# Operands of a graph-attention edge stage move from SBUF to free columns of PSUM banks

**Trace summary.** The page is one execution under the profiler, slowest core; times in us unless marked ns, Lnnn a source line. Parts: engine busy times, 40 slices in busy tenths (PEclk is TensorE's granted clock), DMA queues, the critical chain, the costliest instruction groups (busy, mean ns, idle before and its releaser), DMA issues. The chain is left out here.

```text
span 7181.0 us, 97031 instructions
## 1 busy us (share of the span) xinstructions
PE 6204.1 (86%) x25396; PEld 4188.4 (58%) x25396; DVE 4778.0 (67%) x9039; ACT 3499.2 (49%) x7980; POOL 3013.3 (42%) x3027
## 2 busy tenths in 40 slices
PE   0888998989978899988997889999989756999999
PEld 0855555556676555555666655655556423666666
DVE  4588998965556899987454688999845584232223
ACT  0567777742245777775223577777622211222223
POOL 1177777730015777775001477777700131000000
PEclk9999999989988999998998999999999997999999
DMA  5777777730057777774003877777600201000000
GB/s 147 257 241 216 219 218 217 220 93 32 29 194 253 215 220 222 220 216 144 29 29 122 277 212 217 221 220 222 199 24 32 70 26 24 23 23 23 23 23 18
DMA packets 603202, 1010.75 MB, mean 141 GB/s; under 512 B 113687, under 2 KB 436723, under 8 KB 602835
## 3 DMA queue, kind: packets, MB, share of 16 engines
q0 software_dynamic: 207120, 674.60, 30.9%
q1 hardware_dynamic: 379107, 318.02, 14.9%
q10 hardware_dynamic: 16608, 13.97, 0.6%
HBM read 847.70 MB, written 158.62 MB: 140 GB/s over the span
## 5 line engine op out<-in xcount | busy, mean ns | idle before, releaser
L733 POOL DMA_INDIRECT arena<-scratch_rows,idx_key x2496 | 2680.0, 1074 | 829.7 <-issue 750.9
L818 PE MATMUL psum<-table,arena 128*128 x4992 | 1357.3, 397 | 81.0 <-ACT arena L750 63.5
L818 PEld LDWEIGHTS psum<-table,arena 128*128 128x128 f32 x4992 | 970.9, 198 | 246.1 <-issue 91.2
L832 PE MATMUL psum<-arena 128*128 128x264 f32 x2496 | 840.7, 420 | 266.3 <-issue 249.5
L381 POOL TENSOR_TENSOR arena<-arena 128x4 f32<-128x4 f32 x117 | 24.0, 205 | 2355.8 <-DVE arena L353 2355.8
L903 DVE TENSOR_TENSOR arena<-psum,arena 128x1024 f32<-128x1024 f32 x624 | 756.1, 1212 | 290.2 <-DMA arena<-scratch_rows,idx_key 260.9
L770 ACT COPY table<-psum 128x264 f32 x1248 | 464.4, 372 | 949.9 <-PE psum L836 948.8
L836 PE MATMUL psum<-arena 128*128 128x264 f32 x2496 | 921.2, 452 | 0.0
L757 ACT ACTIVATE arena<-iota_row,keycol 128x128 bf16<-128x128 f32 x2496 | 794.8, 392 | 0.0
L916 DVE TENSOR_TENSOR arena<-arena 128x1024 f32<-128x1024 f32 x624 | 756.9, 1213 | 0.3
L909 DVE TENSOR_REDUCE arena<-arena 128x32 f32<-128x1024 f32 x624 | 752.3, 1206 | 0.5
(11 more groups left out here) (208 smaller groups left out, 8223.2 us busy)
## 6 DMA issues: line engine op xcount, KB each, us to landing
scratch_rows<-arena SPq DMA_DIRECT2D x294, 384.0 KB, 3.0
arena<-scratch_keyrow SPq DMA_DIRECT2D x624, 128.0 KB, 4.1
arena<-scratch_rows,idx_key POOLq DMA_INDIRECT x2496, 4.2
arena<-scratch_state SPq DMA_DIRECT2D x52, 512.0 KB, 3.8
scratch_state<-arena SPq DMA_DIRECT2D x39, 512.0 KB, 2.9
arena<-scratch_state POOLq DMA_DIRECT2D x147, 128.0 KB, 3.2
arena<-scratch_masks SPq DMA_DIRECT2D x156, 96.0 KB
arena<-in_x SPq DMA_DIRECT2D x1, 6656.0 KB, 21.6
```

The source lines that it names most:

```text
L733: pool.indirect_dma_start(out=slots(n)[:, q, 0:KV], out_offset=None, in_=dram.rows, in_offset=bass.IndirectOffsetOnAxis(ap=k.idx_key[:, m: ...
L818: t = pe.matmul(k.psum[:, 2 * (n % 2) + q // 2, (q % 2) * D:(q % 2 + 1) * D], pick_t[n % 2][:, q, :], k.queries[:, ds(blocks[q], 1), :].re ...
L832: pe.matmul(k.psum[:, A_BANK + pair, 0:RW], pick[n % 2][:, 2 * pair, :], rows[:, 0], start=True, stop=True)
```

**Timings so far.**

| What | Value |
|---|---|
| Median of three runs | 7185.98 us (7176.56 to 7204.36) |
| The profiled execution's own time | 7182.54 us |
| Its span in the trace | 7181.0 us |
| TensorE products (PE) busy | 6204.1 us, 86% |
| VectorE (DVE) busy | 4778.0 us, 67% |
| ScalarE (ACT) busy | 3499.2 us, 49% |
| GpSimd (POOL) busy | 3013.3 us, 42% |
| The gathers, 2496 issues on GpSimd | 2680.0 us busy, 829.7 us idle before them |

**Task.**

```python
q_dst = Q[dst]
kt = _typed_transform(K[src], W_E[l], edge_type)
scores = jnp.sum(q_dst * kt, axis=-1) / scale
scores = scores * mu[l].T[edge_type]
m = jax.ops.segment_max(scores, dst, num_segments=N)
m = jnp.maximum(m, -1000000000.0)
e = jnp.exp(scores - m[dst])
s = jax.ops.segment_sum(e, dst, num_segments=N)
w = e / (s[dst] + 1e-10)
agg = jax.ops.segment_sum(V[src] * w[..., None], dst, num_segments=N)
```

**Change tried.** The exponentials are written twice by ScalarE: to columns 264 to 391 of the first sum bank, from which VectorE now reads the weights as it weighs the values, and, as before, beside the value rows in SBUF, from which TensorE sums the denominators. The two scans along the tiles, the first join of the maximum and the rescaling factor stand in the bank of the softmax's small products and no longer in SBUF. In VectorE's list the subtraction and the diagonal go some places later in their step, and in ScalarE's list the distances of the rows are measured ahead of the exponentials.

```diff
-    both, most = a.take([2 * P]), a.take([P])
-    less = both[:, 0:P]
+    less, most = a.take([P]), a.take([P])
...
-    turned_at, ends_at, heads_at, most_at, factor_at = 0, P, P + 32, P + 64, 2 * P + 64
+    turned_at, most_at, ends_at, heads_at, factor_at, decay_at = 0, P, 2 * P, 2 * P + 32, 2 * P + 64, 2 * P + 72
+    weights = k.psum[:, A_BANK, RW:RW + P]
+
+    def misc(at, count):
+        return k.psum[:, MISC, at:at + count]
...
             def exponents(c):
                 act.wait_ge(s["less"], c + 1)
+                act.activation(weights, less, ACT.Exp, scale=-1.0).then_inc(s["weights"], 1)
...
-                ins.then_inc(s["weights"], 1)
+                ins.then_inc(s["written"], 1)
...
-                act.activation(decay, k.psum[:, MISC, factor_at:factor_at + H], ACT.Exp, scale=-1.0).then_inc(s["decay"], 1)
+                act.activation(misc(decay_at, H), misc(factor_at, H), ACT.Exp, scale=-1.0).then_inc(s["decay"], 1)
...
+                if 0 <= old + 1 < NQ:
+                    measure_rows(old + 1)
                 if n >= 6 and (n - 6) % 4 == 0 and (n - 6) // 4 < VK:
                     exponents((n - 6) // 4)
                 if 0 <= old + 1 < NQ:
-                    measure_rows(old + 1)
                     choose(old + 1)
...
                     pe.wait_ge(s["weighed"], n + 1)
+                    if n % 4 == 0:
+                        pe.wait_ge(s["written"], n // 4 + 1)
...
             def weigh(n):
-                if n % 4 == 0:
-                    dve.wait_ge(s["weights"], n // 4 + 1)
+                c, at = divmod(n, 4)
+                if at == 0:
+                    dve.wait_ge(s["weights"], c + 1)
                 rows = slots(n)[:, :, D:KV].rearrange("p q (h d) -> p q h d", h=H)
-                dve.tensor_tensor(rows, rows, along(slots(n)[:, :, KV:KV + H], 3, HD), ALU.mult).then_inc(s["weighed"], 1)
+                by = weights[:, 4 * at * H:4 * (at + 1) * H].rearrange("p (q h) -> p q h", h=H)
+                dve.tensor_tensor(rows, along(by, 3, HD), rows, ALU.mult).then_inc(s["weighed"], 1)
...
-                dve.tensor_tensor(row, row, along(decay, 2, HD), ALU.mult)
+                dve.tensor_tensor(row, along(misc(decay_at, H), 2, HD), row, ALU.mult)
...
-                dve.tensor_tensor(row, row, decay, ALU.mult).then_inc(s["rescaled"], 1)
+                dve.tensor_tensor(row, misc(decay_at, H), row, ALU.mult).then_inc(s["rescaled"], 1)
...
-                if c:
-                    dve.wait_ge(s["weights"], c)
-                dve.tensor_tensor_scan(both[:, 0:P], masks[c % 3][:, 0, :], k.psum[:, MISC, turned_at:turned_at + P], -BIG,
+                dve.tensor_tensor_scan(misc(turned_at, P), masks[c % 3][:, 0, :], misc(turned_at, P), -BIG,
                                        ALU.add, ALU.max).then_inc(s["scanned"], 1)
...
-                dve.tensor_tensor_scan(both[:, P:2 * P][:, ::-1],
+                dve.tensor_tensor_scan(misc(most_at, P)[:, ::-1],
                                        masks[c % 3].rearrange("p a s -> p (a s)")[:, 1:P + 1][:, ::-1],
-                                       both[:, 0:P][:, ::-1], -BIG, ALU.add, ALU.max).then_inc(s["scanned"], 1)
+                                       misc(turned_at, P)[:, ::-1], -BIG, ALU.add, ALU.max).then_inc(s["scanned"], 1)
...
-                if has and at == 2:
-                    subtract(c)
                 if n < NQ:
                     multiply(n)
...
-                if has and at == 2 and c:
-                    make_diag(c)
                 if old >= 0:
                     if old % 4 == 0 and old:
                         rescale(old // 4, blocks[0])
                     add(2 * old, blocks[0])
+                if has and at == 2:
+                    subtract(c)
                 if has and at == 0:
                     scan_back(c)
                 if has and at == 1:
                     enter_visits(c)
+                if has and at == 2 and c:
+                    make_diag(c)
                 if n < NQ:
                     reduce(n)
```

More of the change, by code:

```diff
@@ L663, in build_edges @@
     later = [x.rearrange("p a v -> p (a v)")[:, SC + 1:2 * SC + 2] for x in hand]
-    gap, diag, decay = a.take([1]), a.take([H]), a.take([H])
-    turned_at, ends_at, heads_at, most_at, factor_at = 0, P, P + 32, P + 64, 2 * P + 64
+    gap, diag = a.take([1]), a.take([H])
+    turned_at, most_at, ends_at, heads_at, factor_at, decay_at = 0, P, 2 * P, 2 * P + 32, 2 * P + 64, 2 * P + 72
+    weights = k.psum[:, A_BANK, RW:RW + P]
+    def misc(at, count):
+        return k.psum[:, MISC, at:at + count]
     def slots(n):
@@ L682, in build_edges @@
     names = "away apart pick_t expanded multiplied reduced weighed picked summed added carried cleared weights_in " \
-        "turned scanned spread chain_in chained handed masked entered joined most most_t less weights " \
+        "turned scanned spread chain_in chained handed masked entered joined most most_t less weights written " \
         "gap diag spread_gap decay rescaled " + \
@@ L955, in spread_ends @@
                     dve.wait_ge(s["chain_in"], c)
-                dve.scalar_tensor_tensor(ends, along(both[:, P - 1:P + 1], 2, SC), -1.0e9, along(k.own[:, :], 1, 2),
+                dve.scalar_tensor_tensor(ends, along(misc(most_at - 1, 2), 2, SC), -1.0e9, along(k.own[:, :], 1, 2),
                                          ALU.max, ALU.mult).then_inc(s["spread"], 1)
@@ L985, in join @@
                 dve.wait_ge(s["entered"], c + 1)
-                if c:
-                    dve.wait_ge(s["most_t"], c)
-                dve.scalar_tensor_tensor(most, masks[c % 3][:, 1, :], enter[:, 0:1], both[:, P:2 * P],
+                dve.scalar_tensor_tensor(misc(most_at, P), masks[c % 3][:, 1, :], enter[:, 0:1], misc(most_at, P),
                                          ALU.add, ALU.max).then_inc(s["joined"], 1)
@@ L992, in join_back @@
                 dve.wait_ge(s["joined"], c + 1)
-                dve.scalar_tensor_tensor(most, masks[c % 3][:, 2, :], enter[:, 1:2], most,
+                if c:
+                    dve.wait_ge(s["most_t"], c)
+                dve.scalar_tensor_tensor(most, masks[c % 3][:, 2, :], enter[:, 1:2], misc(most_at, P),
                                          ALU.add, ALU.max).then_inc(s["most"], 1)
@@ L997, in subtract @@
                 dve.wait_ge(s["most_t"], c + 1)
-                dve.scalar_tensor_tensor(less, k.psum[:, MISC, most_at:most_at + P], -1.0e9, scores[c % 2],
+                if c:
+                    dve.wait_ge(s["written"], c)
+                dve.scalar_tensor_tensor(less, misc(most_at, P), -1.0e9, scores[c % 2],
                                          ALU.max, ALU.subtract).then_inc(s["less"], 1)
```

**Effect.** Run time went down by 3.2%.

The kernel after takes 6960.01 us (median of 4 runs, 6955.59 to 6962.02) where the kernel before takes 7184.52 us: a ratio of 0.9683, 95% interval 0.9662 to 0.9703, or 224.5 us less.

The account below looks back on a forecast made before the run. The prediction took GpSimd's gathers to bound the edge stage before and VectorE after, at 5.20 us a step instead of 5.56; 0.36 x 624 = 225 us less gave 6960 us, range 6880 to 7085.

Parts of the forecast that it names:

- GpSimd sets the pace before, since its gathers and their issue gaps fill 996 of 1000 us: Edge stage, 500 to 1500 us: GpSimd's 720 gathers and issue gaps take 779.1 + 217.0 us; a four-gather step takes 5.56 us.
- A gather started inside the weighing is held, one started inside the multiply is not, by the form of the operands: Edge stage: gathers take 1.69 us during the SBUF-only weighing, 0.95 us during the PSUM-and-SBUF multiply; holding adds 0.13 us to the mean.
- Freed, GpSimd needs 5.00 us a step: Edge stage: four gathers at 0.95 + 0.30 us make 5.00 us, 0.55 us less a step.
- VectorE then sets 5.20 us a step, the old step less its waits for gathered rows: Edge stage: VectorE's step without 64 us of DMA waits is (1000 - 64) / 180 = 5.20 us.
- The gain holds for all 624 steps, 0.36 x 624 = 225 us: Edge stages of three layers: 0.36 us saved in each of 624 steps, 225 us less, giving 6960 us.
- The moved subtraction may hide waits and bring a lower time: VectorE's list in the edge stage: hidden waits would take the step towards 5.1 us and the time to 6900 us.
- Reading weights from the bank being summed may delay the weighing: Edge stage: bank sharing with TensorE delays weighing or product some 0.2 us a step, gathers still held, 7300 us; slower: chance 0.04.

**Why the prediction was right, and which step failed.**

The main cause of the 224 us: the weighing of the values multiplied two operands in SBUF, and a gather that GpSimd started meanwhile was held until it ended. The 592 gathers that began inside a weighing took 1.47 us each, the other 1904 took 0.95 us. With the weights read from PSUM the mean gather fell from 1074 to 947 ns, 315 us over 2496 gathers; 73 us of it came back as waits, as the gathers then no longer set the pace. The weighing moved alone, with the new places in the lists, took 6980.4 us; the whole change with the weighing put back took 7142.6 us; before and after are 7184.5 and 6960.0 us.

- *GpSimd sets the pace before, since its gathers and their issue gaps fill 996 of 1000 us.* Right. While it does, the time follows the gathers' time: with only the new places of the instructions in the engines' lists the gathers took 25.5 us more and the kernel 25.6 us more; with the weighing back in SBUF they took 40 us less than before, and the kernel 39 us less.
- *A gather started inside the weighing is held, one started inside the multiply is not, by the form of the operands.* Right, and shown both ways: with the multiply made to read two SBUF operands and the weighing reading PSUM, a gather started in the multiply took 1.83 us, one started in the weighing 0.95 us, and the kernel 7151.0 us. The Trainium skill (SBUF — State Buffer, Who interferes with whom) states: "A DVE instruction with two SBUF inputs contends with a GpSimd instruction that reads SBUF". This trace agrees, with 1.69 against 0.95 us before the change; the gathers read their row numbers (idx_key) from SBUF. The Trainium skill (SBUF — State Buffer, SBUF: two separate sides) also states that whichever of the two starts first has the shared ports for its whole instruction and the other blocks fully. That holds here for the weighing and not for the gather. Before the change a gather that started at 1020.07 us, ahead of the weighing at 1020.17 us, took 0.94 us and the weighing 1.20 us, so neither was held. The longest of all 624 weighings took 1.28 us, against a median of 1.21 us; 8 took over 1.23 us, each with a gather of 0.95 us that began within 0.02 us of it, so a gather held the weighing for some 0.06 us at most.

```profile
1020.07 0.94 POOL L733 DMA_INDIRECT arena<-scratch_rows,idx_key  x1 [0.30 <-issue]
...
1020.17 1.20 DVE L916 TENSOR_TENSOR arena<-arena 128x1024 f32<-128x1024 f32 x1
...
4713.71 1.28 DVE L916 TENSOR_TENSOR arena<-arena 128x1024 f32<-128x1024 f32 x1
4713.73 0.95 POOL L733 DMA_INDIRECT arena<-scratch_rows,idx_key  x1 [0.30 <-issue]
```

- *Freed, GpSimd needs 5.00 us a step.* Right: 4 x (0.947 + 0.30) = 4.99 us, and with TensorE relieved of its clearing products the step came down to 5.00 us, with no idle time between two gathers of a layer longer than 0.32 us.
- *VectorE then sets 5.20 us a step, the old step less its waits for gathered rows.* This step failed. The measured step is 5.15 us, and TensorE sets it: with half of the multiply left out, which took VectorE from 964 to 874 busy us of 1000, the step fell to 5.12 us only and the kernel to 6939.6 us; with the two products of a step left out by which TensorE clears the second sum bank, the step fell to 5.00 us and the kernel to 6838.1 us. The forecast counted VectorE's other idle time as need: 1000 - 903 - 64 = 33 us of the stretch, 0.18 us a step. Once TensorE is relieved, VectorE keeps up with 5.00 us and is busy 4.92 us of them. In the trace of before TensorE looked 905 us busy with 77 us of gaps, and its gaps and stretched products could not be told from need. VectorE comes close behind TensorE, so the two estimates lie near each other.
- *The gain holds for all 624 steps, 0.36 x 624 = 225 us.* The step lost 0.39 us over the whole stages, 242 us in all. The measured 224 us is less, since some 18 us came back outside them, 12.6 us of these in the steps left behind each layer's last gather (138.4 us after, 125.7 us before). The exact agreement of the total is thus luck, two errors that cancel: the gain of the steps some 17 us too small, and the ends of the stages left out.
- *The moved subtraction may hide waits and bring a lower time.* With only the new places of the instructions in the lists the kernel took 7207.7 us, 0.39% more than before; but there the gathers set the pace, so this run could not show what VectorE saves. From 400 to 1400 us the subtraction's waits for TensorE were 4.1 us before and none after, or 0.02 us a step, and VectorE does not set the pace after the change. So the moved subtraction is no part of the gain that any run here shows.
- *Reading weights from the bank being summed may delay the weighing.* Not so: the weighing took 1209 ns against 1213 ns, and the product that sums into that bank 405 ns after and 413 ns before, from 400 to 1400 us.

**What to carry to other kernels.**

Where GpSimd's issue of indirect gathers fills the time, look at the length of the single gathers and not at the mean alone: a floor (0.95 us) with some that are longer points to something that holds them, and the timeline shows which VectorE instruction each long one began in. Moving one of that instruction's two operands to PSUM cost VectorE nothing here (1209 against 1213 ns) and freed the gathers; it paid up to where the next engine's list was full. The busy share did not name that engine: after the change VectorE was busy 964 and TensorE 943 of 1000 us. To name it, relieve the suspects one at a time: here VectorE relieved by half a microsecond a step gave 20 us, and TensorE relieved of two small products a step gave 122 us.

**What the runs showed of the hardware.**

- A gather can be held only near its start, as the rows read here show. Before the change, all 441 gathers that began 0.05 to 1.0 us into the weighing took over 1.0 us, and none that began later than 1.05 us into it. Of the 77 that began up to 0.1 us ahead of it 5 took over 1.0 us, and of 174 in the run with the new places alone 90 did, the earliest 0.06 us ahead. Those that began inside a long instruction ended 0.82 us after it did (1008.99 + 1.69 against 1008.64 + 1.22 us before the change; 1001.83 + 1.83 against 1001.61 + 1.23 us with the multiply on two SBUF operands).
- Short instructions on two SBUF operands held gathers too, but less and not each time. Before the change the scan back along the tiles (0.42 us, its mask in bf16) had 67 gathers begin in it, of which 26 took over 0.965 us, the longest 1.14 us. A gather that began at 1014.73 us, 0.03 us into the second join (0.36 us long, its mask in bf16), took 0.95 us. Of the 33 that began in the first scan, which read PSUM, none took longer than 0.95 us.
- TensorE's granted clock rose along with the shorter step, from 0.97 to 1.00 from 400 to 1400 us. In the trace of before it had dropped at places to the lower of its two levels, 1.2 GHz: from 1005 to 1008 us it was 0.51, after TensorE had been busy 0.33 us of the 1.70 us up to 1004.20 us, and four products then took 1.91 us instead of 1.03 us:

```profile
1002.50:1004.20 1.70, 0.33 (x1) 0.17 (x2) 1.70 (x3) 0.89 (x2) 1.40 (x2) 1.00 0.92 317
...
1005.00:1008.00 3.00, 3.00 (x8) 2.38 (x8) 2.75 (x5) 1.58 (x6) 2.16 (x3) 0.51 0.72 212
```

Such stretches are part of why TensorE looked fuller before than its work was: from 400 to 1400 us its products were busy 902.49 / 179.75 = 5.02 us a step before and 943.11 / 194 = 4.86 us after.
- The diagonal of the gap, an 8 x 8 product with a scalar on VectorE, had a median of 403 ns before and 209 ns after, all operands in SBUF in both. With the new places alone it took 230 ns in the mean from 400 to 1400 us (366 ns before), so its place behind another instruction did that, and not the banks; why is open.
